# A four-layer graph network on one core: the preparation of edges and nodes is reordered

**Profiler page.** One profiled execution on the slowest core, in us unless ns is written; L12 is line 12 of the kernel. 1 busy time (PEld: TensorE's weight loads), 2 busy tenths in 40 slices (PEclk: granted clock), 3 DMA queues, 4 the chain that ended last, 5 costly groups with the idle time before them and its releaser, 6 DMA issues.

```text
span 6179.6 us, 70210 instructions
## 1 busy us (share of the span) xinstructions
PE 3315.2 (54%) x15515; PEld 2818.9 (46%) x15516; DVE 2632.3 (43%) x4823; ACT 668.3 (11%) x1748; POOL 3818.0 (62%) x3545
## 2 busy tenths in 40 slices
PE   5654445444665344344555555536655665564566
PEld 4544444334653333333444444426634444443565
DVE  6852222233453333333322222277654444445865
ACT  2111111100001000000111111100011111111000
POOL 0647777772004777777577777736537777774653
PEclk7566565756876555555555555568875555555787
DMA  3221111113433212111344444435435555553442
GB/s 90 86 91 51 50 50 49 49 48 122 146 97 115 52 52 52 52 52 52 77 105 106 107 106 106 105 72 159 140 97 148 149 148 149 149 148 94 152 131 80
DMA packets 408304, 599.95 MB, mean 97 GB/s; under 512 B 70191, under 2 KB 291256, under 8 KB 406768
## 3 DMA queue, kind: packets, MB, share of 16 engines
q1 hardware_dynamic: 283842, 315.22, 17.1%
q0 software_dynamic: 119808, 278.86, 16.7%
q10 hardware_dynamic: 4318, 2.92, 0.2%
HBM read 405.45 MB, written 194.43 MB: 97 GB/s over the span
## 4 chain that ended last, share of the span: by engine, by line
POOL 43%; issue 25%; PE 13%; DMA 7%; DVE 6%; DVEq 4%; POOLq 1%; ACTq 1%; ACT 0%; SPq 0%
POOL work L676 18%; POOL msgs L642 12%; POOL work L660 12%; PE psA L908 7%; DMA rows_seq<-work 3%; DMA work<-kv_table,idx_ring 2%; DVEq L1098 2%; PE psA L861 1%; DMA work<-gat_table,idx_ring 1%; DVE work L1198 1%; DVE work L1183 1%; PE psT L908 1%; DVE acc L1113 1%; PE psG L908 1%; ACTq L688 1%
## 5 line engine op out<-in xcount | busy, mean ns | idle before, releaser
L676 POOL DMA_INDIRECT work<-kv_table,idx_ring x816 | 829.8, 1017 | 299.6 <-issue 236.4
L642 POOL DMA_INDIRECT msgs<-work,idx_ring x816 | 804.6, 986 | 316.1 <-issue 246.4
L660 POOL DMA_INDIRECT work<-rel_table,idx_ring x816 | 780.7, 957 | 347.5 <-issue 248.4
L676 POOL DMA_INDIRECT work<-gat_table,idx_ring x816 | 794.2, 973 | 282.5 <-issue 241.1
L908 PE MATMUL psA<-work,onehot 128*128 128x136 f32 (+1 forms) x4432 | 658.3, 315 | 252.9 <-DVE acc L1113 125.6
L551 POOL TENSOR_TENSOR work<-work,scores 128x1024 f32<-128x1024 f32 x204 | 475.9, 2352 | 458.6 <-PE psA L908 167.3
L908 PEld LDWEIGHTS psA<-work,onehot 128*128 128x128 f32 x4432 | 629.2, 224 | 280.0 <-issue 276.8
L1070 PE MATMUL psA<-work,onehot 128*128 128x128 f32 x1632 | 417.9, 438 | 625.0 <-DMA work<-rel_table,idx_ring 563.7
L872 PE MATMUL psT<-ident_w,onehot 128*128 128x128 f32 x1632 | 453.4, 433 | 517.8 <-DVE onehot L1102 517.7
L1070 PEld LDWEIGHTS psA<-work,onehot 128*128 128x128 f32 x1632 | 363.3, 328 | 680.1 <-DVE onehot L1107 583.0
L1113 DVE TENSOR_TENSOR acc<-acc,psA 128x128 f32 (+1 forms) x1130 | 324.7, 287 | 812.3 <-PE psA L1070 573.3
(11 more groups left out here) (291 smaller groups left out, 3794.1 us busy)
## 6 DMA issues: line engine op xcount, KB each, us to landing
rows_seq<-work SPq DMA_DIRECT2D x408, 256.0 KB, 2.4
work<-rows_seq SPq DMA_DIRECT2D x204, 512.0 KB, 3.6
work<-msgs SPq DMA_DIRECT2D x102, 516.0 KB, 4.2
msgs<-work,idx_ring POOLq DMA_INDIRECT x816, 2.3
work<-rel_table,idx_ring POOLq DMA_INDIRECT x816, 2.5
work<-gat_table,idx_ring POOLq DMA_INDIRECT x816, 2.6
work<-kv_table,idx_ring POOLq DMA_INDIRECT x816, 2.9
rel_table<-work SPq DMA_DIRECT2D x25, 512.0 KB, 2.6
```

Source lines behind the costliest of these rows:

```text
L642: nc.gpsimd.indirect_dma_start(msgs, bass.IndirectOffsetOnAxis(ap=idx_ring[:, s:s + 1], axis=0), msg_ring[:, s, :], None, bounds_check=PLA ...
L660: nc.gpsimd.indirect_dma_start(row_ring[:, s, :], None, rel_table, bass.IndirectOffsetOnAxis(ap=idx_ring[:, s:s + 1], axis=0)).then_inc(qu ...
L676: nc.gpsimd.indirect_dma_start(ring[:, s, :], None, table, bass.IndirectOffsetOnAxis(ap=idx_ring[:, s:s + 1], axis=0)).then_inc(slot[s], 16)
```

**Starting point.**

| what | value |
|---|---|
| median of 3 runs | 6157.54 us (6157.15 to 6160.56) |
| profiled execution | 6181.4 us, span 6179.6 us |
| PE busy | 3315.2 us, 54% |
| PEld busy | 2818.9 us, 46% |
| DVE busy | 2632.3 us, 43% |
| ACT busy | 668.3 us, 11% |
| POOL busy | 3818.0 us, 62% |
| DMA moved | 599.95 MB, mean 97 GB/s |

**Task.**

```
L0: x += h + relu(batchnorm(segment_sum(edge_weight * (h @ w0)[dst] -> src) + bias))
L1: x += segment_sum((h @ w_rel[type])[src] -> dst)
L2: x += GAT: softmax over the edges of a target of leakyrelu(a_src . h[src] + a_dst . h[dst]), weighted sum of h[src]
L3: x += attention: scores = (Q[dst] . K[src]) / 4 + (edge_attr @ We + be), softmax per target,
         weighted sum of V[src], then @ Wo + bo
```

**Patch.** The change touches the preparation of all five engines:

- SP loads each edge array as 112 and 13 rows instead of 125. `dst` and `src` go first, right after their memsets; `nxt` comes before type and weight, which have a semaphore of their own (`rest_in`).
- ACT loads the last 53 rows of X as 48 and 5, then only w0 and the four blocks of `we_blk` (`first_in`). The other 29 loads (`load_consts`) come behind the square root of the first layer norm and ahead of the copies of the node products. The four loads of a row of `be` are replaced by one of `be` to all partitions. Those who need the others wait for `consts_in` where they need them.
- POOL: the memset of the records covers columns 5 to 15 and stands ahead of the copy of zeros to the tail of `msgs`; the 25 additions into `place` are gone, so the 25 gap DMAs follow directly.
- PE: the matmul with the row of `be` (L953) is gone; each of the four products starts its own sum, on 125 rows.
- ACT copies 125 instead of 128 rows of each bias product into the records.
- DVE: the memset of X's last block and of `we_blk` come before those of type, `nxt` and weight. The counts are written out, with a drain in every second turn and four scratch areas. A rank is placed by a predicated copy from PSUM into `place`, in a list written out.
- `be` is added once to all scores on DVE, after the last message; SP's store of the biases waits for this (`be_add`) instead of `tiles_set`.

```diff
 @block.sync
+    def edge_rows(dst, name, done):
+        for rows in (slice(0, EP16), slice(EP16, EP)):
+            sp.dma_start(dst[rows, :], a[name].rearrange("(p c) -> p c", c=EC)[rows, :]).then_inc(done, 16)
     sp.wait_ge(pads_set, 1)
-    for dst, name in ((dst_i, "dst"), (src_i, "src"), (typ_i, "edge_type_8")):
-        sp.dma_start(dst[0:EP, :], a[name].rearrange("(p c) -> p c", c=EC)).then_inc(edges_in, 16)
-    sp.dma_start(w_in[0:EP, :], a["edge_weight"].rearrange("(p c) -> p c", c=EC)).then_inc(edges_in, 16)
+    edge_rows(dst_i, "dst", edges_in)
+    edge_rows(src_i, "src", edges_in)
+    sp.wait_ge(pads_set, 3)
...
+    edge_rows(typ_i, "edge_type_8", rest_in)
+    edge_rows(w_in, "edge_weight", rest_in)
...
-    sp.wait_ge(tiles_set, 1)
+    sp.wait_ge(be_add, 1)
     sp.dma_start(bias_seq, scores[:, :]).then_inc(bias_out, 16)

 @block.gpsimd
+    pool.wait_ge(work_free, 1)
+    pool.wait_ge(h_t, NB)
+    nc.gpsimd.memset(recs[:, :, POS_ + 1:REC], 0.0).then_inc(work_zero, 1)
     pool.wait_ge(row_zero, 1)
+    pool.wait_ge(x_in, 48)
     pool.dma_start(msgs.rearrange("(p t) w -> p t w", t=T)[:, MG_T:T, :],
...
-    pool.wait_ge(work_free, 1)
-    pool.wait_ge(h_t, NB)
-    nc.gpsimd.memset(recs[:, :, POS_ + 1:EE_], 0.0).then_inc(work_zero, 1)
-    def add_picked(b, i):
-        pool.wait_ge(picked_set, b + 1)
...
-        nc.gpsimd.tensor_tensor(place, place, picked[i], ALU.add).then_inc(place_add, 1)

 @block.scalar
-    act.dma_start(X[0:NLAST, NB - 1, :], a["x"][(NB - 1) * P:N, :]).then_inc(x_in, 16)
+    for rows in (slice(0, NLAST16), slice(NLAST16, NLAST)):
+        act.dma_start(X[rows, NB - 1, :], a["x"][(NB - 1) * P:N, :][rows, :]).then_inc(x_in, 16)
+    act.dma_start(w0[:], a["L0_gnn_weight"]).then_inc(first_in, 16)
+    for i in range(QUAD):
+        act.dma_start(we_blk[EF * i:EF * (i + 1), HEADS * i:HEADS * (i + 1)], a["L3_gnn_We"])\
+            .then_inc(first_in, 16)
...
     std(1)
+    load_consts()
     transpose_out(0, 0)

 @block.tensor
-    pe.wait_ge(consts_in, 16 * N_CONSTS)
+    pe.wait_ge(first_in, 16 * N_FIRST)
     node_products(0, [w0[:]])
...
-        nc.tensor.matmul(psG[:, i % 2, 0, :], ones[0:1, :], be_step[0:1, :], start=True, stop=False)
         for j in range(QUAD):
             k = QUAD * HEADS
             ins = nc.tensor.matmul(psG[0:EP, i % 2, 0, k * j:k * (j + 1)], onehot_t[:, i % 2, j, 0:EP],
-                                   we_blk[:], start=False, stop=(j == QUAD - 1))
+                                   we_blk[:], start=True, stop=True)

 @block.vector
-    with dve.Fori(0, NBX + 1) as b:
-        V.tensor_scalar(hit, key, thr[:, bass.ds(b, 1)], 0.0, ALU.is_lt, ALU.add,
-                        accum_out=cum[:, 0, bass.ds(b, 1)])
...
-        drain()
+    for b in range(NBX + 1):
+        V.tensor_scalar(unused[b % 2], key, thr[:, b:b + 1], 0.0, ALU.is_lt, ALU.add,
+                        accum_out=cum[:, 0, b:b + 1])
+        V.tensor_scalar(unused[2 + b % 2], cnt, thr[:, b:b + 1], 0.0, ALU.is_lt, ALU.add,
+                        accum_out=cum[:, 1, b:b + 1])
+        if b % 2 == 1:
+            drain()
+    drain()
...
+    ranks = [psA[:, 4 * i:4 * i + 4, :].rearrange("p a b -> p (a b)")[:, 0:EC] for i in range(2)]
+    for b in range(NB):
+        V.tensor_tensor_scan(ranks[b % 2], hits[b % 3], zeros, base[:, b:b + 1], ALU.add, ALU.add)
+        if b + 1 < NB:
+            V.tensor_scalar(hits[(b + 1) % 3], key, iota[:, b + 1:b + 2], None, ALU.is_equal)
+        drain()
+        V.copy_predicated(place, hits[b % 3].bitcast(I32), ranks[b % 2])
+    drain()
...
+    V.tensor_tensor(sc_t, sc_t, rep(be[:], T), ALU.add).then_inc(be_add, 1)
     drain()
     V.tensor_scalar(flags[:, 0:CE + 1], flags[:, 0:CE + 1], -BIG, None, ALU.mult)
```

More of the change, by code:

```diff
@@ L33 @@
 NLAST = N - (NB - 1) * P
+NLAST16 = 48
 EP = 125
+EP16 = 112
 EC = E // EP
@@ L684, in _ @@
         def _(act):
-            loads = []
-            def load(dst, src):
-                act.dma_start(dst, src).then_inc(consts_in, 16)
-                loads.append(dst)
             act.dma_start(X[:, 0:NB - 1, :], a["x"][0:(NB - 1) * P, :].rearrange("(b p) f -> p b f", p=P))\
@@ L702, in _ @@
-            for i in range(QUAD):
-                load(be_row[0:1, HEADS * i:HEADS * (i + 1)], a["L3_gnn_be"].rearrange("(o n) -> o n", o=1))
-                load(we_blk[EF * i:EF * (i + 1), HEADS * i:HEADS * (i + 1)], a["L3_gnn_We"])
-            for h in range(HEADS):
-                for i in range(2):
-                    load(att_col[HD * h:HD * (h + 1), i:i + 1],
-                         a["L2_gnn_att"][h, HD * i:HD * (i + 1)].rearrange("(n o) -> n o", o=1))
-            assert len(loads) == N_CONSTS
+            for rows in (slice(0, NLAST16), slice(NLAST16, NLAST)):
+                act.dma_start(X[rows, NB - 1, :], a["x"][(NB - 1) * P:N, :][rows, :]).then_inc(x_in, 16)
@@ L1225, in _ @@
             V.memset(dst_i, PADKEY)
-            V.memset(src_i, PADKEY)
+            V.memset(src_i, PADKEY).then_inc(pads_set, 1)
+            V.memset(X[:, NB - 1, :], 0.0)
+            V.memset(we_blk[:], 0.0).then_inc(pads_set, 1)
             V.memset(typ_i, 0)
@@ L1229, in _ @@
             V.memset(w_in, 0.0).then_inc(pads_set, 1)
-            V.memset(X[:, NB - 1, :], 0.0)
-            V.memset(we_blk[:], 0.0).then_inc(pads_set, 1)
             V.memset(ones[:], 1.0)
@@ L1346, in _ @@
             drain()
-            def rank(b, i):
-                V.tensor_tensor_scan(ranks[i], hits[i], zeros, base[:, bass.ds(b, 1)], ALU.add, ALU.add)
-                if not (isinstance(b, int) and b == 0):
-                    dve.wait_ge(picked_set, b)
-                V.tensor_scalar(hits[1 - i], key, iota[:, bass.ds(b + 1, 1)], None, ALU.is_equal)
-                drain()
-                if not isinstance(b, int) or b >= 2:
-                    dve.wait_ge(place_add, b - 1)
-                V.tensor_tensor(picked[i], ranks[i], hits[i], ALU.mult).then_inc(picked_set, 1)
-            rank(0, 0)
-            rank(1, 1)
-            with dve.Fori(1, (NB - 1) // 2) as g:
-                for i in range(2):
-                    rank(g * 2 + i, i)
-            rank(NB - 1, 0)
+            for b in range(NB):
+                V.tensor_tensor_scan(ranks[b % 2], hits[b % 3], zeros, base[:, b:b + 1], ALU.add, ALU.add)
+                if b + 1 < NB:
+                    V.tensor_scalar(hits[(b + 1) % 3], key, iota[:, b + 1:b + 2], None, ALU.is_equal)
+                drain()
+                V.copy_predicated(place, hits[b % 3].bitcast(I32), ranks[b % 2])
+            drain()
             dve.wait_ge(work_zero, 1)
```

70 lines of the change are left out of this document (34 added, 36 removed).

**After the run.** The kernel now needs 0.89% less time.

The median fell from 6157.34 us (4 runs) to 6104.85 us (4 runs, 6095.53 to 6109.75): ratio 0.9911, 95% interval 0.9897 to 0.9925, 52.5 us less. The forecast was 6079, 79 us less; the result lies inside the range of 6060 to 6108, 3 us from its upper end and 26 us above the point.

What follows compares the result with a forecast made beforehand. It took the preparation's chain before the first message DMA, with PE and DVE both full, as what sets the gain. 68.1 us to the record store plus 11 at the gather made 79: 6157.5 to 6079, range 6060 to 6108.

Steps and rivals of the forecast that it cites:

- Part 1: Load of X: later copy of zeros and split 53 rows bring X at 11.5 us; gain 20.7.
- Part 2: First layer norm: DVE's 12.10 us wait for squares goes; 29 loads on ACT cost 13.7; node products 23.7 us sooner.
- Part 3: POOL's memset grows to 11 columns and 7.7 us, 5.6 more on the path; gain at this point 18.1.
- Part 4: PE's edge-bias steps without the bias-row matmul: 2.66 us instead of 3.38; nineteen steps before the counts save 13.7 us.
- Part 5: Moved copy of zeros meets the edge-attribute loads: 4 us of waiting; PE reaches the counts at 110.7, 27.8 sooner.
- Part 6: DVE's counts written out: about 12 us less on DVE, worth nothing because PE comes only at 110.7.
- Part 7: DVE's ranks: 25 turns of 3.39 us instead of 4.93, ending 66.3 sooner; POOL's gap DMAs beside them cost 0.
- Parts 8 and 9: Record store 68.1 us sooner, gather 11 more; `be` addition (6.9 us) and waiting bias store covered by POOL's scatters.
- (a): Copy of zeros starves edge attributes throughout, or blocks reach PE late: 9 to 20 us instead of 4; chance 0.2.
- (b): Constants' issue on ACT blocks again, or X comes after 11.5: 10 to 20 us on the chain; chance 0.12.
- (c): In DVE's ranks, predicated copy costs 1.88 or compares wait for POOL: 22 us, total 6101; chance 0.1.
- (d): PE's edge steps get faster than 2.66; only the first half counts, 10 to 15 us, total 6066; chance 0.06.

Runs made afterwards that it cites:

- control pair: Kernel before and changed kernel, each run again unchanged with a profile of its own: ratios 0.9997 and 0.9908 to the kernel before, profiled spans 6157.1 and 6116.8 us.

**Why the prediction was right, and where its steps failed.**

**Right in sign and in range, and right in the mechanism of the preparation.** By its own parts:

- Part 1: X at 11.5 forecast, 11.93 measured, 20.3 us. That the 53 rows were a cause is shown (3.8 us); that the copy of zeros was another is argued, not shown. The Trainium skill ("DMA: Bandwidth & Descriptors", "Why a DMA increments its semaphore by 16 and not by 1") would have the 53 rows alone hold X back; the run shows some 4 of 20 for that, with the copy of zeros out of the way; beside that copy it may be more.
- Part 2: root at 22.7 forecast, 23.14 measured; ACT free at 36.6 forecast, 37.09 measured, 16 loads in 7.53. Right.
- Part 3: 7.7 forecast, 7.44. Start 50.3 forecast, 50.80. Right.
- Part 4: a step was costed at 2.66 and takes 2.41 (L795 starts at 184.19, 186.60 and 189.02; rows below). Before, the attribute copies (L792) start at 156.21, 159.63 and 163.06: the step was 3.43, not the 3.38 that I had from a count of matmuls, and it lost 1.02, not 0.72. The mis-sized term is what goes with L953. Its own 0.72 went, and 0.29 beside it: the transposes start 0.87 ahead of what follows them instead of 1.00, and the products 1.54 ahead of the next transposes instead of 1.70. Why is not shown. Nineteen steps gave 19.4 us where 13.7 were forecast.
- Part 5: 4 us of waiting forecast, 7 measured, inside the bounds. From 70 to 74 us q1 moved 0.07 MB beside q0's 0.52, from 78 to 82 us 0.43 without: the collision is the one described. Parts 4 and 5 nearly cancel: PE reaches the counts at 111.23, forecast 110.7.
- Part 6: DVE waits 22.3 us for PE before the flag, the 22 forecast. Worth nothing there, right.
- Part 7: the turn was forecast at 3.39 and takes 3.41; the predicated copy 1.04 instead of 0.99. The ranks were to end at 204.7; the last copy starts at 204.69 and takes 1.04. The last copy of biases starts at 192.22, 12.5 us ahead of it, not 4 to 5, because of the shorter steps. The gaps beside them cost DVE nothing, as taken.
- Parts 8 and 9, gather: 208.2 forecast for the store, 209.39 measured; 229 forecast for the gather, 228.61.

**The step that failed is in part 9:** "DVE's addition of 128 x 6528 costs 6.9 ... Both are covered by POOL's scatters". The duration was right, 6.95. The cover was not: POOL is the bound of that stage, and I had asked only whether DVE had time, not whether the cover itself goes on. POOL was held for the length of the addition, 6 us more than the 2.5 that the flags held it before. The price that I named for the case without cover, 7, was the true one. My part 7 had dismissed such a hold from the length of L1410, a DVE row with one input. The length to look at was POOL's. The gap DMAs took 0.97 as a rule, but in the timeline of before the one that starts beside L1410 took 1.38, and the one that starts 0.54 into L1413, with two SBUF inputs, 1.30:

```profile
276.65 1.38 POOL L599 DMA_INDIRECT msgs<-bn,gap_i  x1 [0.30 <-issue]
...
277.79 1.00 DVE L1413 TENSOR_TENSOR onehot<-onehot 26x816 f32<-26x816 f32 x1
278.33 1.30 POOL L599 DMA_INDIRECT msgs<-bn,gap_i  x1 [0.30 <-issue]
```

The kernel after shows the same a second time, in the ranks: the scans, with two SBUF inputs, make POOL's gap DMAs long by turns (its timeline, with the steps of the edge biases behind them).

```profile
151.08 0.98 POOL L599 DMA_INDIRECT msgs<-bn,gap_i  x1 [0.30 <-issue]
152.36 1.83 POOL L599 DMA_INDIRECT msgs<-bn,gap_i  x1 [0.30 <-issue]
154.50 0.98 POOL L599 DMA_INDIRECT msgs<-bn,gap_i  x1 [0.30 <-issue]
...
184.19 0.59 ACT L795 ACTIVATE onehot<-psT 128x500 f32<-128x500 f32 x1 [0.50 <-PE psT L948]
...
186.60 0.59 ACT L795 ACTIVATE onehot<-psT 128x500 f32<-128x500 f32 x1 [0.50 <-PE psT L948]
...
192.22 0.28 ACT L800 ACTIVATE work<-psG 125x128 f32<-125x128 f32 x1 [1.29 <-PE psG L958]
```

Part 7 said that POOL costs DVE nothing, and that is so; the harm goes the other way, and there it was hidden, since POOL was free until 228.61. The Trainium skill (SBUF — State Buffer, "Who interferes with whom") infers that a `tensor_tensor` with two SBUF inputs leaves descriptor generation alone. Here it does not: 8.52 us with two SBUF inputs, 0.98 beside the addition with one. The same section also says that two SBUF inputs do hold up a GpSimd instruction that reads SBUF. The trace agrees if the indirect DMA, which takes its places from `idx_ring` in SBUF, counts as one; no run separates the two.

**The step that was missing:** the sum stopped at the first message DMA, on the premise that "what is won there shifts the rest". The written-out counts and ranks (parts 6 and 7) lengthen DVE's program by 129 instructions as written, 183 as compiled, ahead of three long loops, and the sums of L0 pay 25 us for where their loop then lies. Part 6 even costed the written-out counts at nothing, and named what covers them; their length has no cover. It is the largest error, 24.5 to 27.0 us. (The runs moved DVE's program as a whole; counts and ranks were not put back into loops one by one.)

**A third one, unexplained:** the median of the message DMAs went from 969 to 980 ns in every kernel with the change, 816 x 11 ns = 9 us. With 6 for the held one this makes the 14.6 of the control pair. No run took it apart.

The balance with the controls: -76.3 + 9 + 6 + 27 - 5 = -39; the timed runs say -52 to -54, the first pair of profiles -79. That the first pair hits the forecast is chance: the profiled execution of before was 24 us above its median, as the prediction said, and the second execution shows that excess spread over the stages (9.9 us of it in the first three rows of the table, 10.3 in the last). That the timed result lies in the range is in part luck as well: the range reached to 6108 for rivals (a) to (c), and what filled it was none of them. (a) asked for 9 us or more and 7 were seen, (b), (c), (e) and (f) did not occur, (d)'s faster steps did, but the ranks bound the second half and the collision took the first. The difference between forecast and result is put down to the messages and the sums, which no rival named. The amounts agree roughly: these cost 42 us in the control pair and 5 come back elsewhere, while the timed runs lie 25 to 26 us above the forecast, and two executions of one kernel differ by up to 22.5.

**What to carry to other kernels.**

Who says "hidden under engine E" must ask two things: has the hidden work's own engine time, and does E go on at its pace beside it. A long vector operation with two SBUF inputs beside indirect DMAs is better given one input from PSUM, or put where POOL waits anyway. And unrolling a short loop in a long program is no local act: compare the code packets of the later loops before and after, for a loop of some 550 instructions can pay 1.5 us a turn for its new place. Count its place in the compiled program, not in the source.

**What the runs showed of the hardware that I had not expected.**

- Code is fetched again in each turn of the sums' loop, which has 556 instructions on DVE: about 94 / 16 = 6 packets of 8 KB on q14, and 7 with the loop at other places. The packets carry no engine's name; that the seventh is DVE's follows from the runs that moved DVE's code alone or PE's alone. DVE's unseen waits are 88 to 96 us over the stage even at best. The Trainium skill ("Runtime: NRT & Kernel Launch", "Instruction fetch mechanics") says that a taken branch to a target outside the window at hand forces a fetch, and the trace agrees: most of these waits stand at the head of a turn. It speaks of blocks of 16 KB, where the packets of q14 carry 8 (a second code queue, q8, brings 25 packets of 16 KB in the whole execution), and concludes "kernels prefer full unrolling", while here unrolling two loops cost a third one 25 us.
- A held indirect DMA waits for DVE's next instruction as well: 8.52 us span the addition and the flags in bf16 (L1492) behind it, and the latter alone held one for 2.5 us in the kernel before. The reduction of 6.95 us behind them held none.
- COPY_PREDICATED of 128 x 800 from PSUM costs 1.04 us, hardly more than a product of the same size (0.99).
